# Experts' up products in a fused transformer kernel: fp32 products against three single passes of high and low parts

## Chip, cores, metric

One NeuronCore of a Trainium2 chip. The metric is the device time of one launch in microseconds, from the slowest core (here the only one). Engines are named as the profile names them: PE is TensorE (PEld its weight loads), DVE VectorE, ACT ScalarE, POOL GpSimd, SP the engine that issues most DMAs. Line numbers are those of the kernel before.

## What is computed

Six blocks on x of shape (2, 1024, 128), fp32: a routed attention block, a causal attention, the routed block again, a mixture of experts, a linear attention, and the same mixture again. The change touches the two mixtures (each is one "stage" below):

```
xn = x * rsqrt(mean(x*x) + eps) * ln_w
vals, idx = top_k(xn @ Wg + bg, 2);  w = softmax(vals)
for e in 8 experts:                      # W1a, W1b: 128 x 512, W2: 512 x 128
    a = xn @ W1a[e] + b1a[e];  b = xn @ W1b[e] + b1b[e]
    out += w[e] * ((silu(a) * b) @ W2[e] + b2[e])
x = x + 0.5 * out
```

## The kernel before

The kernel is written engine by engine, with semaphores. Each engine runs its instructions in the order written, so the order of work is the order of each engine's loop. A producer adds to a semaphore (`then_inc`) and a consumer waits for a count (`wait_ge`); `at(name, i, n)` is the count n within stage i.

**A mixture stage** (the functions `moe` of each engine) first routes: 2,048 tokens with 2 picks each are placed in 23 tiles (`NTILE`) of 256 slots (`TS`), each tile of one expert. The normalised rows are stored to DRAM (`xs`). Then, per tile j:

- SP (lines 370 to 378) loads the expert's record (`raw`, 836 KB: W1a, W1b, W2 and the biases) into one of 6 buffers. Tiles 0 and 1 go first, the rest once tile 0's rows are there; from tile 6 on a load waits until output j-6 is done.
- GpSimd gathers the tile's rows with two indirect DMAs (`gather`, line 486) into one of 4 buffers. The loop of lines 505 to 515 issues the gathers of tile j+3, waits for output j (`y`) and scatters it with two indirect DMAs (line 513).
- TensorE (lines 1694 to 1701) does, in this order, `up(j)`, `rows_in(j+1)`, `down(j-1)`. `rows_in` transposes the two row blocks into PSUM bank 7 (line 1667). `up` makes, for each of 4 slices f of 128 hidden columns, one product with W1a and one with W1b, of 256 columns each (line 1679), into PSUM banks k % 3 and 3 + k % 3; from k = 3 on it waits for `h` of three slices before. `down` makes 8 products of 128 columns (line 1690). An fp32 product is two weight loads and two product records in the profile; each record streams the columns twice.
- ScalarE (lines 1292 to 1304) applies silu with the bias to each slice (line 1301) and, behind the four, copies the next tile's transposed rows out of PSUM, scaled by ln_w (`rows_in`, line 1289).
- VectorE (lines 864 to 868) forms h = (b + bias) * silu (`hidden`, line 840), then for tile j-1 the mixing weights (lines 850 to 853), the bias (line 857) and the scaling (line 861) of the output (`rows_out`).

In the steady tile one of each follows: 16 product records of line 1679, 2 of line 1667, 16 of line 1690.

Elsewhere the change touches the start of the program (lines 308, 309, 1081, 1351, 1752) and two signals of the linear attention (lines 451, 454, 926, 1722). Products on operands in the rounded type F32R, which take one pass, already exist in the routed block: line 1373 multiplies such a high and a low part of the rows (384 columns each) with one-hot matrices, written by VectorE (line 658) and ScalarE (line 1161).

Of the kernel before, what the change touches and what calls it, by code (L numbers as in the profile page):

```python
# [20 lines left out]
P, LOG_P = 128, 7  # L21
B, T, D = 2, 1024, 128
NT = B * T // P
TB = T // P
HALF = 512
NC = B * T // HALF
# [24 lines left out]
E_, F_ = 8, 512  # L51
# [46 lines left out]
    "moe": dict(ms=1, rootms=1, gatep=1, pick=1, rank=1, columns=1, rows=4, slots=1, index=2, counts=1, passed=4, gap=1, expgap=1, mix=1, table=1,  # L98
                stored_rows=16 * NC, xtp=NTILE, xt=NTILE, up=NTILE * FT, silu=NTILE * FT, h=NTILE * FT,
                down=NTILE, sum=NTILE, y=NTILE, ysum=NC),  # L100
# [3 lines left out]
def build(nc, a, out, n_sub, start=0):  # L104
    ctx = ExitStack()
    with ctx:
# [66 lines left out]
        def rounded(name, at_word, shape):  # L173
# [74 lines left out]
        v |= carve([("iota", P // 2), ("E", PICKS * COLS // 2)], wv[:, :])  # L248
        v |= carve([("raw", WSLOT * EW), ("xt", XSLOT * HT * ROW), ("xT", 2 * TS),
                    ("sl", 3 * TS), ("hT", 2 * FT * TS), ("y", YSLOT * HT * D), ("apart", 4096), ("yf", NT * 2 * D)])  # L250
        lg, eq_, re_ = (v[k].rearrange("p (t e) -> p t e", t=NT) for k in ("lg", "eq", "re"))
# [16 lines left out]
        xt = v["xt"].rearrange("p (i h w) -> p i h w", i=XSLOT, h=HT)  # L268
        xTt = v["xT"].rearrange("p (i n) -> p i n", i=2)
        sl = v["sl"].rearrange("p (i n) -> p i n", i=3)  # L270
# [34 lines left out]
        def _(sp):  # L305
            for t in range(4):
                sp.dma_start(X[:, 4 * t:4 * t + 4, :], a["x"][:, 4 * t:4 * t + 4, :]).then_inc(sem(f"chunk_in{t}"), 16)
            sp.dma_start(consts[:, :], a["consts"]).then_inc(sem("const_in"), 16)
            sp.dma_start(wr[:, :], a["wr"]).then_inc(sem("wr_in"), 16)
            for n in ("wq", "wk", "wv", "wout", "nullk", "nulltok"):  # L310
# [95 lines left out]
        def _(pool):  # L406
# [41 lines left out]
            def lin(i):  # L448
                if i:
                    pool.wait_ge(sem("x_done"), i)  # L450
                nc.gpsimd.memset(lV[:, :, D:D + 1], 1.0).then_inc(sem("ones", i), 1)
                pool.wait_ge(sem("smallw_in"), 48)
                pool.wait_ge(*at("xn", i, NT))
                nc.gpsimd.tensor_tensor(X[:, :, :], X[:, :, :],
                                        linc[:, LC_BP:LC_BP + D].unsqueeze(1).broadcast_to([P, NT, D]), ALU.add
                                        ).then_inc(sem("bias", i), 1)

# [69 lines left out]
        def _(dve):  # L527
# [239 lines left out]
            def moe(i):  # L767
# [65 lines left out]
                dve.wait_ge(*at("index", i, 2))  # L833

                def hidden(j):
# [45 lines left out]
            def lin(i):  # L881
# [44 lines left out]
                dve.wait_ge(*at("bias", i, 1))  # L926
                for c in range(NC):
# [151 lines left out]
            def setup():  # L1079

                dve.wait_ge(sem("const_in"), 16)
# [27 lines left out]
        def _(act):  # L1109
# [166 lines left out]
            def moe(i):  # L1276
                before = kinds[:i].count("moe")
                act.wait_ge(sem("smallw_in"), 48)
                layer_norm(i)
                preload(ACT.Exp)  # L1280
                act.wait_ge(*at("gap", i, 1))
                nc.scalar.activation(gw[:, 1, :], gw[:, 0, :], ACT.Exp).then_inc(sem("expgap", i), 1)
                preload(ACT.Silu)

                def rows_in(j):
                    act.wait_ge(*at("xtp", i, j + 1))
                    if j >= 2:
                        act.wait_ge(*at("up", i, FT * (j - 1)))
                    nc.scalar.activation(xTt[:, j % 2, :], ps[:, 7, 0:TS], ACT.Copy, scale=moec[:, MC_LNW:MC_LNW + 1]
                                         ).then_inc(sem("xt", i), 1)  # L1290

                rows_in(0)
                for j in range(NTILE):
                    slot, n = (before * NTILE + j) % WSLOT, (before * NTILE + j) // WSLOT
# [31 lines left out]
        def _(pe):  # L1326
# [21 lines left out]
            def ffn(i):  # L1348
                normalising(i, 14)
                transposes(i)  # L1350
                pe.wait_ge(sem("wr_in"), 16)
                for c in range(NC):
# [274 lines left out]
            def moe(i):  # L1627
# [33 lines left out]
                def rows_in(j):  # L1661
                    slot, n = (before * NTILE + j) % XSLOT, (before * NTILE + j) // XSLOT
                    pe.wait_ge(sem(f"xt_in{slot}"), 16 * HT * (n + 1))
                    if j:
                        pe.wait_ge(*at("xt", i, j))
                    for h in range(HT):
                        ins = nc.tensor.transpose(ps[:, 7, P * h:P * (h + 1)], xt[:, slot, h, 0:D], ident)
                    ins.then_inc(sem("xtp", i), 1)

                def up(j):  # L1670
                    slot, n = (before * NTILE + j) % WSLOT, (before * NTILE + j) // WSLOT
# [31 lines left out]
            def lin(i):  # L1703
# [18 lines left out]
                pe.wait_ge(*at("ones", i, 1))  # L1722
                pe.wait_ge(*at("krelu", i, NC))
# [27 lines left out]

            pe.wait_ge(sem("const_in"), 16)
            for i, kind in enumerate(kinds):
# [107 lines left out]
```

## Time and profile before

| | |
|---|---|
| median of 3 runs | 967.31 us (965.48 to 968.43) |
| the profiled execution | 967.05 us, of which span 965.2 us |
| mean granted clock of TensorE | 0.871 of full speed |
| busy, share of span | PE 75%, PEld 56%, DVE 56%, ACT 41%, POOL 36% |
| stage one, first up product to last down product | 569.8 to 702.3 us |
| stage two | 808.2 to 943.3 us |

The span runs from the first to the last instruction of the profiled execution; its own time is 1.85 us longer. Every row quoted below is from this one execution. Durations stand in microseconds where the row says us, and in ns where it says ns. A bracket at the end of a timeline row gives how long the engine sat idle before, and what ended the wait; "issue" means that the profile shows nothing that it waited for. A row that holds several instructions gives the time from the start of the first to the end of the last. Two instructions of one engine can overlap in their records.

### The profile page before, as it was taken

The page shows a single profiled execution, that of the slowest core. Times are in us where ns is not written, and L with a number is a line of the kernel's source. Part 1 is how long each engine was busy: PE and PEld are TensorE (multiplying, and loading weights), DVE is VectorE, ACT ScalarE, POOL GpSimd, SP SyncE. Part 2 cuts the span into 40 slices and gives each one's busy share as a digit, 9 for nine tenths or more (in the row PEclk, how much of TensorE's full clock was granted, in tenths as well). Part 3 has the DMA queues.
Part 4 walks back from the last instruction along what each step waited for, and adds up shares of the span by engine and source line. Part 5 has one row for each costly group of instructions (what it writes and reads, how often), then busy time and mean ns, then how long its engine had stood idle before and what let it go on. Part 6 is the DMA issues. An engine that isn't in the chain of part 4 may idle for free.

```text
span 965.2 us, 13712 instructions
## 1 busy us (share of the span) xinstructions
PE 719.5 (75%) x4902; PEld 537.0 (56%) x4908; DVE 538.2 (56%) x1503; ACT 393.1 (41%) x697; POOL 345.9 (36%) x376
## 2 busy tenths in 40 slices
PE   3059798716999997129898769999927677999990
PEld 3046587311222225026588758998826575899880
DVE  6996666860111116897675645555555873555452
ACT  2044340535999993225340214344406022343330
POOL 2163111311323222136020145777531023677643
PEclk9569899856999998759999679999968877999995
DMA  7000000299600000000000165667230016666714
GB/s 265 0 1 1 1 1 8 68 173 206 90 1 1 2 1 2 0 0 1 1 1 5 39 219 176 217 192 205 61 98 1 1 45 235 185 198 222 190 33 141
DMA packets 33887, 79.29 MB, mean 82 GB/s; under 512 B 5192, under 2 KB 19784, under 8 KB 33304
## 3 DMA queue, kind: packets, MB, share of 16 engines
q1 hardware_dynamic: 27928, 66.21, 23.9%
q0 software_dynamic: 5888, 12.16, 5.3%
q8 instruction: 41, 0.67, 0.3%
q14 instruction: 30, 0.25, 0.1%
HBM read 62.47 MB, written 15.50 MB: 81 GB/s over the span
## 4 chain that ended last, share of the span: by engine, by line
PE 53%; DVE 22%; DMA 8%; issue 6%; ACT 6%; POOL 2%; SPq 1%; ACTq 0%; DVEq 0%; POOLq 0%
PE ps L1679 14%; PE ps L1690 8%; PE ps L1596 4%; ACT arena L1270 4%; PE ps L1373 3%; PE ps L1498 3%; DMA arena<-xs,wq 3%; DMA arena<-scr_k 3%; DVE arena L610 2%; DVE arena L615 2%; PE ps L1579 2%; PE ps L1469 2%; PE ps L1443 2%; PE ps L1480 2%; DVE wk L818 2%
## 5 line engine op out<-in xcount | busy, mean ns | idle before, releaser
L1679 PE MATMUL ps<-arena 128*128 128x256 f32 x736 | 170.6, 386 | 2.8 <-issue 1.5
L1679 PEld LDWEIGHTS ps<-arena 128*128 128x128 f32 x736 | 139.0, 194 | 21.5 <-issue 3.7
L1301 ACT ACTIVATE arena<-ps,arena 128x256 f32<-128x256 f32 x184 | 87.3, 474 | 150.6 <-PE ps L1679 79.1
L1270 ACT ACTIVATE arena<-ps 128x512 f32<-128x512 f32 (+3 forms) x192 | 138.2, 827 | 16.7 <-PE ps L1579 15.4
L840 DVE SCALAR_TENSOR_TENSOR arena<-ps,arena 128x256 f32<-128x256 f32 x184 | 88.9, 483 | 92.3 <-ACT arena L1301 92.3
L513 POOL DMA_INDIRECT yd<-arena,wq x92 | 90.9, 989 | 77.3 <-DVE arena L861 62.5
L486 POOL DMA_INDIRECT arena<-xs,wq x92 | 89.7, 975 | 42.0 <-issue 18.9
L1690 PE MATMUL ps<-arena 128*128 128x128 f32 x736 | 91.1, 278 | 2.2 <-DVE arena L861 2.2
L1690 PEld LDWEIGHTS ps<-arena 128*128 128x128 f32 x736 | 87.1, 194 | 2.7 <-issue 2.6
L475 POOL TENSOR_SCALAR_AFFINE_SELECT arena<-arena 128x512 f32<-128x512 f32 x64 | 40.8, 637 | 128.2 <-ACT arena L1270 128.2
L1596 PE MATMUL ps<-arena 128*32 128x512 f32 (+3 forms) x768 | 83.8, 502 | 2.4 <-DVE arena L1066 1.6
L1337 PE MATMUL ps<-consts 128*128 128x128 f32 x302 | 52.4, 353 | 40.5 <-DVE wq L877 18.0
L1337 PEld LDWEIGHTS ps<-consts 128*128 128x128 f32 x302 | 50.3, 264 | 41.7 <-DVE wq L877 18.2
L1061 DVE COPY arena<-ps 128x512 f32<-128x512 f32 x16 | 11.1, 692 | 111.6 <-PE ps L1596 111.6
L1579 PE MATMUL ps<-arena 51*128 51x512 bf16 (+3 forms) x384 | 53.9, 338 | 23.8 <-DMA arena<-scr_k 17.8
L1579 PEld LDWEIGHTS ps<-arena 51*128 51x128 bf16 x384 | 14.3, 94 | 84.5 <-ACT arena L1270 56.5
L431 POOL TENSOR_TENSOR arena<-consts,arena 128x256 f32<-128x256 f32 x32 | 32.8, 1061 | 59.7 <-DVE arena L652 59.7
L1361 PE MATMUL ps<-identb,arena 128*128 128x128 bf16 x8 | 1.2, 306 | 70.9 <-DVE arena L650 70.9
L445 POOL TENSOR_TENSOR arena<-arena 128x520 f32<-128x520 f32 x16 | 16.9, 1057 | 88.4 <-DVE arena L727 88.4
L494 POOL TENSOR_SCALAR wq<-wq 128x23 f32<-128x23 f32 x16 | 8.3, 541 | 105.3 <-DVE wq L804 105.3
L1123 ACT ACTIVATE rt<-rt 128x16 f32<-128x16 f32 (+1 forms) x7 | 1.5, 214 | 104.9 <-DVE rt L579 104.9
L857 DVE TENSOR_TENSOR arena<-ps,arena 128x256 f32<-128x256 f32 x46 | 19.5, 424 | 43.6 <-PE ps L1690 43.6
(245 smaller groups left out, 1263.6 us busy)
## 6 DMA issues: line engine op xcount, KB each, us to landing
arena<-in_wall SPq DMA_DIRECT2D x46, 836.0 KB, 4.6
arena<-yd SPq DMA_DIRECT2D x8, 512.0 KB, 5.4
arena<-scr_q SPq DMA_DIRECT2D x4, 768.0 KB, 14.5
arena<-scr_k SPq DMA_DIRECT2D x4, 768.0 KB, 19.6
xs<-Xn SPq DMA_DIRECT2D x8, 260.0 KB, 4.6
scr_q<-arena SPq DMA_DIRECT2D x4, 384.0 KB, 6.3
scr_k<-arena SPq DMA_DIRECT2D x4, 384.0 KB, 4.7
arena<-xs,wq POOLq DMA_INDIRECT x92, 3.1
```

Of the source, the lines that this page charges most:

```text
L431: nc.gpsimd.tensor_tensor(KD[:, t % 8], iota1[:, 0:NK].unsqueeze(1).broadcast_to([P, G, NK]), posT[:, jj, 32 * c + G:32 * c + 2 * G].unsqu ...
L475: nc.gpsimd.affine_select(out=blk, in_=blk, pattern=[[0, HG], [1, P]], compare_op=ALU.is_ge, fill=0.0, base=0, channel_multiplier=-1).then ...
L486: nc.gpsimd.indirect_dma_start(out=xt[:, slot, h, :], out_offset=None, in_=xs, in_offset=bass.IndirectOffsetOnAxis(ap=tokidx[:, HT * j + h ...
L513: nc.gpsimd.indirect_dma_start(out=yd, out_offset=bass.IndirectOffsetOnAxis(ap=dest[:, HT * j + h:HT * j + h + 1], axis=0), in_=y_[:, slot ...
L840: nc.vector.scalar_tensor_tensor(out=hT[:, j % 2, f, :], in0=ps[:, 3 + k % 3, 0:TS], scalar=raw[:, slot, EW_BB + f:EW_BB + f + 1], in1=sl[ ...
L1270: nc.scalar.activation(Pa[:, s_ % 3, 2 * u:2 * u + 2, 0:n], ps[:, 2 * w:2 * w + 2, 0:n], ACT.Exp, scale=AD ** -0.5).then_inc(sem("exp", i), 1)
L1301: nc.scalar.activation(sl[:, k % 3, :], ps[:, k % 3, 0:TS], ACT.Silu, bias=raw[:, slot, EW_BA + f:EW_BA + f + 1]).then_inc(sem("silu", i), 1)
L1337: mm(ps[:, bank, 0:P], ident, ident, start=True, stop=True)
L1579: ins = mm(ps[:, 2 * (k % 3) + par, 0:n], Ks[64 * par:64 * par + R_ALL, h2, T * b + P * kt:T * b + P * (kt + 1)], Qs[64 * par:64 * par + R ...
L1596: ins = mm(ps[32 * j:32 * j + 32, 6 + u % 2, q0:HALF], Va[:, TB * b + kt, VW * h:VW * h + 32], Pa[:, s_ % 3, j, 0:HALF - q0], start=(kt == ...
L1679: ins = mm(ps[:, bank, 0:TS], raw[:, slot, w + P * f:w + P * (f + 1)], xTt[:, j % 2, :], start=True, stop=True)
L1690: ins = mm(ps[:, 6, D * h:D * (h + 1)], hT[:, j % 2, f, P * h:P * (h + 1)], raw[:, slot, EW_2 + D * f:EW_2 + D * (f + 1)], start=(f == 0), ...
```

## The change

The up products no longer take fp32 operands. Rows x and weights w are each split on the chip into a high part in the type F32R and a low part, what is left. A product is then three accumulated products of one pass: wh xh + wh xl + wl xh. `rows_high` and `weights_high` make the high parts on ScalarE, `rows_low` and `weights_low` the low ones on VectorE; the weights of tile j+1 are split slice by slice between the silus and `h` of tile j, W1a's and W1b's slice in one instruction of 2 x 128 columns. TensorE waits per slice for `wl`, and per tile for `xl`. ScalarE now waits for the weights' DMA, one tile ahead. The parts have two buffers each; a spacer in SBUF goes.

```diff
+def rows_low(j):                                     # VectorE
+    dve.wait_ge(*at("xh", i, j + 1))
+    if j >= 2:
+        dve.wait_ge(*at("up", i, FT * (j - 1)))
+    nc.vector.scalar_tensor_tensor(out=xl[:, j % 2, :], in0=ps[:, 7, 0:TS], scalar=moec[:, MC_LNW:MC_LNW + 1],
+                                   in1=xh[:, j % 2, :].bitcast(F32), op0=ALU.mult, op1=ALU.subtract
+                                   ).then_inc(sem("xl", i), 1)
+def weights_low(j, f):                               # VectorE
+    dve.wait_ge(*at("wh", i, FT * j + f + 1))
+    if j >= 2 and f == 0:
+        dve.wait_ge(*at("up", i, FT * (j - 1)))
+    nc.vector.tensor_tensor(wl[:, j % 2, :, part], w_up[:, slot, :, part], wh[:, j % 2, :, part].bitcast(F32),
+                            ALU.subtract).then_inc(sem("wl", i), 1)
+for f in range(FT):
+    weights_low(0, f)
+rows_low(0)
 def hidden(j):
     for f in range(FT):
...
+        if j + 1 < NTILE:
+            weights_low(j + 1, f)
 for j in range(NTILE + 1):
     if j < NTILE:
         hidden(j)
+    if j + 1 < NTILE:
+        rows_low(j + 1)
     if j:
         rows_out(j - 1)
```

```diff
-def rows_in(j):                                      # ScalarE
+def rows_high(j):
     act.wait_ge(*at("xtp", i, j + 1))
...
-    nc.scalar.activation(xTt[:, j % 2, :], ps[:, 7, 0:TS], ACT.Copy, scale=moec[:, MC_LNW:MC_LNW + 1]
+    nc.scalar.activation(xh[:, j % 2, :], ps[:, 7, 0:TS], ACT.Copy, scale=moec[:, MC_LNW:MC_LNW + 1]
+def weights_high(j, f):
+    if f == 0:
+        act.wait_ge(sem(f"w_in{slot}"), 16 * (n + 1))
+        if j >= 2:
+            act.wait_ge(*at("up", i, FT * (j - 1)))
+    nc.scalar.activation(wh[:, j % 2, :, P * f:P * (f + 1)], w_up[:, slot, :, P * f:P * (f + 1)], ACT.Copy
+                         ).then_inc(sem("wh", i), 1)
-rows_in(0)
+for f in range(FT):
+    weights_high(0, f)
+rows_high(0)
 for j in range(NTILE):
-    act.wait_ge(sem(f"w_in{slot}"), 16 * (n + 1))
     for f in range(FT):
...
+        if j + 1 < NTILE:
+            weights_high(j + 1, f)
     if j + 1 < NTILE:
-        rows_in(j + 1)
+        rows_high(j + 1)
```

```diff
 def rows_in(j):                                      # TensorE
     if j:
-        pe.wait_ge(*at("xt", i, j))
+        pe.wait_ge(*at("xl", i, j))
...
 def up(j):
-    pe.wait_ge(sem(f"w_in{slot}"), 16 * (n + 1))
-    pe.wait_ge(*at("xt", i, j + 1))
+    pe.wait_ge(*at("xl", i, j + 1))
     for f in range(FT):
         k = FT * j + f
+        pe.wait_ge(*at("wl", i, k + 1))
         if k >= 3:
             pe.wait_ge(*at("h", i, k - 2))
-        for bank, w in ((k % 3, EW_A), (3 + k % 3, EW_B)):
-            ins = mm(ps[:, bank, 0:TS], raw[:, slot, w + P * f:w + P * (f + 1)], xTt[:, j % 2, :],
-                     start=True, stop=True)
+        for half in range(2):
+            part = (slice(None), j % 2, half, slice(P * f, P * (f + 1)))
+            for n, (w, x) in enumerate(((wh, xh), (wh, xl), (wl, xh))):
+                ins = mm(ps[:, 3 * half + k % 3, 0:TS], w[part], x[:, j % 2, :], start=n == 0, stop=n == 2)
         ins.then_inc(sem("up", i), 1)
```

The rest merges semaphores: the router weights' DMA (line 309) counts on the signal of the constants, so that VectorE's set-up (line 1081) and TensorE's start (line 1752) wait for 32 instead of 16 and line 1351 goes; and the signals of lines 451 and 454 become one, waited for at 1 and 2 in lines 1722 and 926.

## Rows read from the trace of the kernel before

**Rows 1.** the profile page: the span, and the costliest lines of the chain of waits

```profile
span 965.2 us, 13712 instructions
...
PE ps L1679 14%; PE ps L1690 8%; PE ps L1596 4%; ACT arena L1270 4%; PE ps L1373 3%; PE ps L1498 3%; DMA arena<-xs,wq 3%; DMA arena<-scr_k 3%; DVE arena L610 2%; DVE arena L615 2%; PE ps L1579 2%; PE ps L1469 2%; PE ps L1443 2%; PE ps L1480 2%; DVE wk L818 2%
```

**Rows 2.** timeline of a steady tile, stage one: start us, us, engine, line, operation

```profile
626.61 3.62 PE L1679 MATMUL ps<-arena 128*128 128x256 f32 x16
...
630.26 0.47 ACT L1301 ACTIVATE arena<-ps,arena 128x256 f32<-128x256 f32 x1 [0.39 <-PE ps L1679]
630.28 1.95 PE L1690 MATMUL ps<-arena 128*128 128x128 f32 x16
...
630.64 0.47 ACT L1289 ACTIVATE arena<-ps,moec 128x256 f32<-128x256 f32 x1
630.77 0.48 DVE L840 SCALAR_TENSOR_TENSOR arena<-ps,arena 128x256 f32<-128x256 f32 x1 [0.38 <-ACT arena L1301]
631.17 0.15 DVE L850 TENSOR_TENSOR wq<-wq,arena 128x2 f32<-128x2 f32 x1
...
632.07 3.62 PE L1679 MATMUL ps<-arena 128*128 128x256 f32 x16
...
632.78 0.42 DVE L861 TENSOR_TENSOR arena<-arena,wq 128x256 f32<-128x256 f32 x1
633.18 0.47 ACT L1301 ACTIVATE arena<-ps,arena 128x256 f32<-128x256 f32 x1 [2.08 <-issue]
633.49 0.99 POOL L513 DMA_INDIRECT yd<-arena,wq  x1 [0.61 <-DVE arena L861]
```

**Rows 3.** window 593 to 697: PE, PEld, DVE, ACT, POOL busy, clock, DMA

```profile
593.00:697.00 104.00, 103.29 (x636) 92.99 (x635) 57.34 (x166) 42.53 (x93) 71.02 (x73) 1.00 0.59 174
```

**Rows 4.** timeline of GpSimd in stage one, one tile

```profile
655.45 1.00 POOL L513 DMA_INDIRECT yd<-arena,wq  x1 [0.61 <-DVE arena L861]
...
659.34 0.96 POOL L486 DMA_INDIRECT arena<-xs,wq  x1 [0.31 <-issue]
660.91 1.00 POOL L513 DMA_INDIRECT yd<-arena,wq  x1 [0.61 <-DVE arena L861]
```

**Rows 5.** timeline of TensorE, one-pass products of line 1373 at full clock

```profile
434.29 0.51 PE L1373 MATMUL ps<-S,xn_high 128*128 128x384 f32 x2
...
435.33 0.51 PE L1373 MATMUL ps<-S,xn_low 128*128 128x384 f32 x2
```

**Rows 6.** timeline of ScalarE, a 256-element operation and its follower

```profile
187.48 0.42 ACT L1220 ACTIVATE arena<-arena 128x256 f32<-128x256 f32 x1 [0.90 <-POOL arena L469]
187.80 0.26 ACT L1221 ACTIVATE arena<-ps 128x128 f32<-128x128 f32 x1
```

**Rows 7.** line 1161 on ScalarE: duration ns min/median/max

```profile
L1161 ACT ACTIVATE S<-arena,warm x32: 491/493/496, 59.1 to 443.6; 128x256 fp32r<-128x256 f32 x32
```

**Rows 8.** timeline, the first rows of stage one and their first product

```profile
569.16 0.47 ACT L1289 ACTIVATE arena<-ps,moec 128x256 f32<-128x256 f32 x1 [18.11 <-PE ps L1667]
...
569.78 5.38 PE L1679 MATMUL ps<-arena 128*128 128x256 f32 x16 [0.66 <-ACT arena L1289]
```

**Rows 9.** gathers of line 486 issued between 597 and 665

```profile
DMA to landing us min/median/max: 2.5/2.9/3.7
```

**Rows 10.** timeline of the program's start

```profile
16.08 1.96 PE L1354 MATMUL ps<-XT,wr 128*32 128x512 f32 x8
...
20.64 0.17 DVE L1089 TENSOR_TENSOR bound<-attw 128x8 f32<-128x8 f32 x1 [3.55 <-DMA attw<-in_attw]
```

**Rows 11.** timeline, line 861 beside a gather's issue

```profile
587.50 0.96 POOL L486 DMA_INDIRECT arena<-xs,wq  x1 [0.30 <-issue]
587.86 0.42 DVE L861 TENSOR_TENSOR arena<-arena,wq 128x256 f32<-128x256 f32 x1
```

**Rows 12.** line 658 on VectorE: duration ns min/median/max

```profile
L658 DVE TENSOR_TENSOR S<-consts,arena x32: 691/1096/1101, 56.5 to 441.3; 128x512 fp32r<-128x512 f32 x32
```

**Rows 13.** chain of waits, late in stage one: start us, us, what

```profile
670.25 4.50 DMA arena<-xs,wq
```

More of the change, by code:

```diff
@@ L98 @@
     "moe": dict(ms=1, rootms=1, gatep=1, pick=1, rank=1, columns=1, rows=4, slots=1, index=2, counts=1, passed=4, gap=1, expgap=1, mix=1, table=1,
-                stored_rows=16 * NC, xtp=NTILE, xt=NTILE, up=NTILE * FT, silu=NTILE * FT, h=NTILE * FT,
+                stored_rows=16 * NC, xtp=NTILE, xh=NTILE, xl=NTILE, wh=NTILE * FT, wl=NTILE * FT, up=NTILE * FT, silu=NTILE * FT, h=NTILE * FT,
                 down=NTILE, sum=NTILE, y=NTILE, ysum=NC),
@@ L248, in build @@
         v |= carve([("iota", P // 2), ("E", PICKS * COLS // 2)], wv[:, :])
-        v |= carve([("raw", WSLOT * EW), ("xt", XSLOT * HT * ROW), ("xT", 2 * TS),
-                    ("sl", 3 * TS), ("hT", 2 * FT * TS), ("y", YSLOT * HT * D), ("apart", 4096), ("yf", NT * 2 * D)])
+        v |= carve([("raw", WSLOT * EW), ("xt", XSLOT * HT * ROW), ("xh", 2 * TS), ("xl", 2 * TS), ("wh", 2 * 2 * F_), ("wl", 2 * 2 * F_),
+                    ("sl", 3 * TS), ("hT", 2 * FT * TS), ("y", YSLOT * HT * D), ("yf", NT * 2 * D)])
+        xh, xl = (rounded(n, carve.at[n], [P, 2, TS]) for n in ("xh", "xl"))
+        wh, wl = (rounded(n, carve.at[n], [P, 2, 2, F_]) for n in ("wh", "wl"))
         lg, eq_, re_ = (v[k].rearrange("p (t e) -> p t e", t=NT) for k in ("lg", "eq", "re"))
@@ L268, in build @@
         xt = v["xt"].rearrange("p (i h w) -> p i h w", i=XSLOT, h=HT)
-        xTt = v["xT"].rearrange("p (i n) -> p i n", i=2)
+        w_up = raw[:, :, EW_A:EW_A + 2 * F_].rearrange("p i (k w) -> p i k w", k=2)
         sl = v["sl"].rearrange("p (i n) -> p i n", i=3)
@@ L308, in _ @@
             sp.dma_start(consts[:, :], a["consts"]).then_inc(sem("const_in"), 16)
-            sp.dma_start(wr[:, :], a["wr"]).then_inc(sem("wr_in"), 16)
+            sp.dma_start(wr[:, :], a["wr"]).then_inc(sem("const_in"), 16)
             for n in ("wq", "wk", "wv", "wout", "nullk", "nulltok"):
@@ L450, in lin @@
                     pool.wait_ge(sem("x_done"), i)
-                nc.gpsimd.memset(lV[:, :, D:D + 1], 1.0).then_inc(sem("ones", i), 1)
+                nc.gpsimd.memset(lV[:, :, D:D + 1], 1.0).then_inc(sem("ones_bias", i), 1)
                 pool.wait_ge(sem("smallw_in"), 48)
@@ L455, in lin @@
                                         linc[:, LC_BP:LC_BP + D].unsqueeze(1).broadcast_to([P, NT, D]), ALU.add
-                                        ).then_inc(sem("bias", i), 1)
+                                        ).then_inc(sem("ones_bias", i), 1)
             def attn(i):
@@ L833, in moe @@
                 dve.wait_ge(*at("index", i, 2))
+                def rows_low(j):
[6 more added lines that the diff above has]
+                def weights_low(j, f):
+                    slot = (before * NTILE + j) % WSLOT
+                    part = slice(P * f, P * (f + 1))
+                    dve.wait_ge(*at("wh", i, FT * j + f + 1))
[6 more added lines that the diff above has]
+                rows_low(0)
                 def hidden(j):
@@ L925, in lin @@
                     nc.vector.tensor_tensor(loc[:, sl_], loc[:, sl_], ps[:, 4 + c, :], ALU.add).then_inc(sem("sum", i), 1)
-                dve.wait_ge(*at("bias", i, 1))
+                dve.wait_ge(*at("ones_bias", i, 2))
                 for c in range(NC):
@@ L1079, in setup @@
             def setup():
-                dve.wait_ge(sem("const_in"), 16)
+                dve.wait_ge(sem("const_in"), 32)
                 nc.vector.memset(onezero[:, 0, :], 1.0)
@@ L1288, in rows_in @@
                         act.wait_ge(*at("up", i, FT * (j - 1)))
-                    nc.scalar.activation(xTt[:, j % 2, :], ps[:, 7, 0:TS], ACT.Copy, scale=moec[:, MC_LNW:MC_LNW + 1]
-                                         ).then_inc(sem("xt", i), 1)
-                rows_in(0)
+                    nc.scalar.activation(xh[:, j % 2, :], ps[:, 7, 0:TS], ACT.Copy, scale=moec[:, MC_LNW:MC_LNW + 1]
+                                         ).then_inc(sem("xh", i), 1)
+                def weights_high(j, f):
+                    slot, n = (before * NTILE + j) % WSLOT, (before * NTILE + j) // WSLOT
+                    if f == 0:
[7 more added lines that the diff above has]
+                rows_high(0)
                 for j in range(NTILE):
-                    slot, n = (before * NTILE + j) % WSLOT, (before * NTILE + j) // WSLOT
-                    act.wait_ge(sem(f"w_in{slot}"), 16 * (n + 1))
+                    slot = (before * NTILE + j) % WSLOT
                     for f in range(FT):
@@ L1670, in up @@
                 def up(j):
-                    slot, n = (before * NTILE + j) % WSLOT, (before * NTILE + j) // WSLOT
-                    pe.wait_ge(sem(f"w_in{slot}"), 16 * (n + 1))
-                    pe.wait_ge(*at("xt", i, j + 1))
+                    pe.wait_ge(*at("xl", i, j + 1))
                     for f in range(FT):
                         k = FT * j + f
+                        pe.wait_ge(*at("wl", i, k + 1))
                         if k >= 3:
                             pe.wait_ge(*at("h", i, k - 2))
-                        for bank, w in ((k % 3, EW_A), (3 + k % 3, EW_B)):
-                            ins = mm(ps[:, bank, 0:TS], raw[:, slot, w + P * f:w + P * (f + 1)], xTt[:, j % 2, :],
-                                     start=True, stop=True)
+                        for half in range(2):
+                            part = (slice(None), j % 2, half, slice(P * f, P * (f + 1)))
+                            for n, (w, x) in enumerate(((wh, xh), (wh, xl), (wl, xh))):
+                                ins = mm(ps[:, 3 * half + k % 3, 0:TS], w[part], x[:, j % 2, :], start=n == 0, stop=n == 2)
                         ins.then_inc(sem("up", i), 1)
@@ L1721, in lin @@
                        ).then_inc(sem("lqp", i), 1)
-                pe.wait_ge(*at("ones", i, 1))
+                pe.wait_ge(*at("ones_bias", i, 1))
                 pe.wait_ge(*at("krelu", i, NC))
@@ L1750, in lin @@
                     ins.then_inc(sem("lproj", i), 1)
-            pe.wait_ge(sem("const_in"), 16)
+            pe.wait_ge(sem("const_in"), 32)
             for i, kind in enumerate(kinds):
```

1 line of the change is left out of this document (removed).

## The prediction

> **What bounds the kernel now.** I read the page first. Its chain of waits gives 14% and 8% of the span to the expert stages' up and down products (lines 1679 and 1690), its two largest entries [rows 1]. So the question is one tile's period, repeated 23 times in each of two stages. The timeline of a steady tile shows it: the up products start at 626.61 and again at 632.07, so a tile takes 5.46 us, made of 3.45 for the 16 up passes, 0.22 for the transposes and 1.79 for the down products, with no gap [rows 2]. The window view confirms it: over 104 us of stage one TensorE is busy for 103.29 at a granted clock of 1.00, its 2.4 GHz level [rows 3]. ScalarE and VectorE only follow.
>
> GpSimd is the one to notice. It issues two scatters and two gathers a tile; four starts in a row are 3.89 us apart, 1.30 each, so four need 5.18 us, and GpSimd waits only 0.3 us more per tile (0.61, of which 0.30 also stands between issues with no wait) for the scaled output of line 861 [rows 4]. It stands 5% below the present bound.
>
> **TensorE.** A tile's up products are 8 fp32 products, 16 records of 216 ns (3.45 / 16) that stream 256 columns twice each. They become 24 passes of 256 columns. The only one-pass products of this type in the trace are 384 wide: six of them (three lines of two) start within 1.04 us, 173 ns each, at the upper clock [rows 5]; 384 columns at 2.4 GHz are 160 ns, so a pass has 13 ns on top. A 256-column pass is then 107 + 13 = 120 ns. The bounds are 112 ns (a down pass, which streams 2 x 128 columns: 1.79 us over 16) [rows 2] and 173 ns (all of the 384-wide one). With 120 ns one f step takes p = 0.72 us instead of 0.86, the up products 2.88 instead of 3.45, and TensorE's own tile 4.89 us.
>
> **ScalarE.** Per tile it gains four copies of 2 x 128 weight columns (high part). An SBUF-to-SBUF ScalarE operation of 256 elements is followed 0.33 us after its start by the next one [rows 6]; one that writes the rounded type, with a bias operand, lasts 493 ns, the upper bound [rows 7]. A silu is followed 0.38 us after its start by the next operation [rows 2]. So one f step is about 0.71 us on ScalarE: just under p.
>
> **VectorE.** Per tile it gains four subtractions (low weights) and one scaled subtraction (low rows). Line 840 lasts 484 ns, but the next operation starts 0.40 us after it, so 0.08 overlaps [rows 2]; line 861, also 256 elements from SBUF, lasts 0.42, so a weights subtraction should hold the engine 0.34. One f step: d = 0.74 us. Bounds: 0.74, and 0.91 if nothing overlaps any more (0.48 + 0.42). The low rows cost 0.48, since the products wait for their end.
>
> **The new dependency loop.** A first up product of the next tile now waits for: silu of f = 0 (p + 0.25 after the tile's start; at present 633.18 - 632.07 - 0.86 = 0.25), line 840 0.51 later, four steps d on VectorE, the low rows 0.48, and the way back to TensorE, 0.15 (line 1289 ends at 569.63, the product starts at 569.78 [rows 8]). Sum: 0.97 + 0.51 + 2.96 + 0.48 + 0.15 = 5.07 us. The high rows do not come later: silu of f = 3 at 2.16 after the first, then 0.38, 0.33 and 0.47, in all 3.37 with the hand-over, against VectorE's 3.47. So engines alone would give 5.07 a tile.
>
> **What comes late next: the gathers.** With four row buffers, the gather of tile j+4 stands behind the scatter of tile j on GpSimd. Line 861 ends at 633.20, 0.29 later starts the scatter, 3.89 later the second gather starts [rows 2, 4]; it lands after 2.5 to 3.7 us [rows 9]. From transposes j+4 to output j+4 it is now 2.06 + 2 x 5.46 + 1.13 = 14.1 us (first number: gap and down products; last: line 861 ends 1.13 after up products start). So four tiles need 18.3 us + landing; 4 x 5.46 = 21.8 leaves room for landings of 3.6. After the change the same sum is 4.18 + 2.06 + 2 x 5.07 + 1.13 = 17.5 + landing: 5.0 to 5.3 us a tile, 5.2 at 3.3. GpSimd's own 5.18 lies in the same place. I take 5.20.
>
> **Sum.** 22 steps between 23 tiles, two stages, 5.46 - 5.20 = 0.26 each: 11.4 us. The last tile's up products, with no split of a next tile behind them, save 0.57 a stage: 1.1. Ahead of tile 0 the low rows add 0.5 to the chain; its faster products give that back, and GpSimd's first scatter stands still anyway: 0. Splitting tile 0's weights runs on idle engines while gathers land; if the cover failed it would cost 4 x 0.42 = 1.7 a stage. Against the profiled execution of 967.05 us (span 965.2, 0.3 under the median of 967.31): 967.05 - 12.5 = 954.5.
>
> **Parts at no cost.** The consts signal now also counts the router weights, queued right behind. A later arrival would delay set-up and the first transposes, but VectorE then waits until 20.64 for attention weights, while the router products start at 16.08 [rows 10]; without that cover it is one 16 KB transfer, below 1 us. ScalarE's weight wait moves one tile ahead (silus of the tile in hand stand behind it); six buffers load tiles earlier, so it should find them there. Merging the two GpSimd signals of the linear attention keeps their order. The new buffers take the place of a spacer and add no transfer.
>
> **A rule against the change.** Line 861 has two SBUF inputs and ran from 587.86 while a gather was being issued from 587.50; both kept their usual 0.42 and 0.96 us [rows 11]. But line 658, with two SBUF inputs beside a GpSimd tensor operation, goes from 691 to 1,096 ns [rows 12]. The Trainium skill, "SBUF — State Buffer", section "Who interferes with whom", says that a VectorE instruction with two SBUF inputs contends with a GpSimd instruction that reads SBUF, as the indirect DMAs do for their indices; the overlap above does not show it. By that rule the sum would be the third rival's.
>
> **Rivals.**
> 1. *Slower: VectorE is the bound.* The overlap of 0.08 an operation is seen where the next one has nothing to wait for; now every operation of the f loop waits for a silu or a copy. If it goes, d = 0.91 and the loop is 5.75: +0.29 x 44 = +13, 980 us. It decides from d = 0.84 on. For: 0.71, 0.72 and 0.74 lie so close that each step can wait for another. Against: line 850 also follows a wait and overlaps. 0.15.
> 2. *No change: gathers hold the tile.* Landings of 4.2 to 4.5, as one late in stage one [rows 13], would set 5.4 to 5.5: about 966. Against: the steady stretch has at most 3.7 [rows 9]. 0.15.
> 3. *Slower: port contention.* Weight subtractions lengthened by line 658's 0.40 give d = 1.14, a tile of 6.67, +53: 1,020. 0.07.
> 4. *Slower: a narrow pass is not cheaper than a wide one.* 173 ns: TensorE alone 4 x 1.04 + 2.01 = 6.17, +31: 998. This is also where the change would fail to do what it says. 0.05.
>
> **How the numbers follow.** The forecast case (0.58) spans 949 (5.07 a tile, nothing else holding: -18) to 963 (5.38, landings of 4.0). The range, 946 to 981, adds rivals 1 and 2 and leaves out rivals 3 and 4 (0.12) and a little at the low end. About 0.3% (2.9 us) is what a measurement of this kernel can tell from no change: faster 0.58, same 0.15, slower 0.27.
>
> **What would show it.** Up products near 2.9 us a tile at clock 1.00; tile starts 5.1 to 5.3 apart; TensorE with a gap of 0.2 to 0.4 before each tile's first product, ended by the low rows; GpSimd with almost no idle time but the 0.3 between issues. Wrong if tile starts are over 5.46 apart (then see whether VectorE's f step is over 0.84), if the weights subtraction lasts well over 0.42, if passes start over 140 ns apart, or if the clock leaves 1.00 in the steady stretch.

## The result: 1.9% slower, and the profile after

The changed kernel takes 983.06 us (median of 10 runs, 980.12 to 986.66) against 965.86 for the kernel before (10 runs). The ratio is 1.0187, 95% interval 1.0162 to 1.0213. The prediction was 954.5 us and faster. The profiled execution of the changed kernel took 974.16 us and is one of its fastest, so it shows the causes, but some 9 us less of them than the median has. Line numbers from here on are those of the changed kernel: 1719 up products, 1706 transposes, 1729 down products, 1338 silu, 1325 high weights, 863 h, 851 low weights, 841 low rows, 886 scaling, 488 gathers, 515 scatters.

The page: span and busy times of the engines, then the chain of waits by line.

```profile
span 972.4 us, 15118 instructions
...
PE 697.5 (72%) x5270; PEld 535.8 (55%) x5276; DVE 608.2 (63%) x1733; ACT 442.8 (46%) x881; POOL 353.6 (36%) x376
...
POOL yd L515 6%; DMA arena<-xs,wq 6%; POOL arena L488 5%; PE ps L1635 4%; ACT arena L1297 4%; PE ps L1729 3%; PE ps L1412 3%; PE ps L1537 3%; DMA arena<-scr_k 3%; DVE arena L612 2%; DVE arena L617 2%; PE ps L1719 2%; PE ps L1618 2%; PE ps L1508 2%; PE ps L1482 2%
```

In [rows 1] the chain ran through the up and down products with 14% and 8%. Now its first entries are GpSimd's scatters, the gathers' DMAs and GpSimd's gathers, 17% together, and the down products hold 3%. TensorE is busy for 697.5 us instead of 719.5, yet the span grew by 7.2. What TensorE saved, it waits.

What was costed came out. The timeline of TensorE in a tile: two neighbouring passes and the tile's first silu.

```profile
621.07 0.28 PE L1719 MATMUL ps<-xl,wh 128*128 128x256 f32 x1
...
621.19 0.28 PE L1719 MATMUL ps<-xh,wl 128*128 128x256 f32 x1
...
621.87 0.47 ACT L1338 ACTIVATE arena<-ps,arena 128x256 f32<-128x256 f32 x1 [2.02 <-PE ps L1719]
```

Passes start 0.12 us apart, as taken from the 384-wide ones; only the second pass of each tile starts 0.20 to 0.22 after the first. From the groups of instructions (busy us in all, mean ns of one, idle before):

```profile
L515 POOL DMA_INDIRECT yd<-arena,wq x92 | 96.5, 1049 | 82.3 <-DVE arena L886 61.2
...
L488 POOL DMA_INDIRECT arena<-xs,wq x92 | 91.8, 998 | 42.0 <-issue 27.1
...
L1325 ACT ACTIVATE wh<-arena 128x256 fp32r<-128x256 f32 x184 | 74.4, 407 | 23.2 <-DMA arena<-in_wall 23.2
...
L851 DVE TENSOR_TENSOR wl<-arena,wh 128x256 fp32r<-128x256 f32 x184 | 75.7, 414 | 0.1
```

High weights last 407 ns and low weights 414, neither lengthened. But GpSimd's scatters went from 989 to 1,049 ns and its gathers from 975 to 998. Two rows of the timeline show where that comes from, and four where it does not (line 851 is the weights subtraction, line 863 the product h, which has one tensor operand in SBUF and one in PSUM and writes as many columns):

```profile
600.94 0.42 DVE L851 TENSOR_TENSOR wl<-arena,wh 128x256 fp32r<-128x256 f32 x1
...
601.00 1.22 POOL L515 DMA_INDIRECT yd<-arena,wq  x1 [0.30 <-issue]
```

```profile
622.76 1.00 POOL L515 DMA_INDIRECT yd<-arena,wq  x1 [0.30 <-issue]
622.77 0.44 DVE L851 TENSOR_TENSOR wl<-arena,wh 128x256 fp32r<-128x256 f32 x1
```

```profile
586.86 0.48 DVE L863 SCALAR_TENSOR_TENSOR arena<-ps,arena 128x256 f32<-128x256 f32 x1
587.00 0.98 POOL L515 DMA_INDIRECT yd<-arena,wq  x1 [0.30 <-issue]
```

At 601.00 a scatter begins while VectorE is 0.06 us into a weights subtraction, and takes 1.22 us. At 622.76 the scatter begins 0.01 us ahead of the subtraction and takes 1.00, while the subtraction takes 0.44 instead of 0.41. The one that comes second is lengthened, and GpSimd the more the earlier in the subtraction it comes: in the traces of this and the other kernels, scatters that begin 0.13 and 0.16 us into one take 1.14 and 1.11, one that begins 0.31 into one 0.985. At 587.00 a scatter begins 0.14 us into h and keeps 0.98. This is so throughout the execution: the 32 scatters that begin in the first 0.2 us of a weights subtraction take 1.09 to 1.25 us, 1.16 on average, and the 18 that begin in the first 0.2 us of h take 0.985 to 1.00. With the subtractions one behind the other through most of the tile, GpSimd often comes second.

The other row to read is the fifth tile of stage one. Timeline: the second gather of tile 4, a weight load of SP, tile 4's transposes.

```profile
584.43 0.96 POOL L488 DMA_INDIRECT arena<-xs,wq  x1 [0.30 <-issue]
...
585.09 0.33 SPq L379 DMA_DIRECT2D arena<-in_wall  x1
...
590.46 0.53 PE L1706 MATMUL ps<-consts,arena 128*128 128x128 f32 x2 [4.17 <-DMA arena<-xs,wq]
```

The 836 KB weight load is issued 0.66 us behind the gather, and the gather's rows are there only 6.03 us after its start. In the kernel before, tile 4's gather started at 587.50 and its transposes at 591.56, 4.06 later, with the weight load issued at 589.03, which is 1.53 us behind the gather. In the changed kernel TensorE stood still for 4.17 us. Over the whole execution (who waited for whom: us in all, times, longest), before and after:

```profile
PE ps L1667 <- DMA arena<-xs,wq: 7.2, 6, 2.1
```

```profile
PE ps L1706 <- DMA arena<-xs,wq: 33.0, 21, 4.3
```

Most of the long waits cost once more. The window view (busy times, clock, DMA) on both sides of the 2.88 us wait at 624 to 626.9, and two passes behind it:

```profile
597.00:626.00 29.00, 25.40 (x212) 24.55 (x210) 24.41 (x75) 17.72 (x48) 22.50 (x22) 1.00 0.70 202
626.00:631.00 5.00, 4.14 (x25) 4.14 (x26) 1.63 (x6) 0.47 (x1) 1.30 (x2) 0.72 0.44 176
```

```profile
629.80 0.41 PE L1719 MATMUL ps<-xl,wh 128*128 128x256 f32 x1
...
630.01 0.41 PE L1719 MATMUL ps<-xh,wl 128*128 128x256 f32 x1
```

TensorE idled, and its granted clock was 0.72 in the next 5 us; passes start 0.21 us apart, which is 256 columns at 1.2 GHz, and such a tile takes 6.53 us on average instead of 4.97. Five of the six waits of 2.3 us or more were followed by such a tile; the one of 2.79 (tile 19 of stage two) was not, its next step is 4.95.

The transposes of tiles 5, 6, 7, 10 and 11 in TensorE's timeline:

```profile
597.01 0.38 PE L1706 MATMUL ps<-consts,arena 128*128 128x128 f32 x2
...
603.15 0.44 PE L1706 MATMUL ps<-consts,arena 128*128 128x128 f32 x2 [1.00 <-DMA arena<-xs,wq]
...
608.09 0.38 PE L1706 MATMUL ps<-consts,arena 128*128 128x128 f32 x2
...
626.86 0.44 PE L1706 MATMUL ps<-consts,arena 128*128 128x128 f32 x2 [2.88 <-DMA arena<-xs,wq]
...
633.37 0.38 PE L1706 MATMUL ps<-consts,arena 128*128 128x128 f32 x2
```

From tile 5 to 6 it is 6.14 us, with a wait of 1.00 at its end; from 6 to 7, with none, 4.94; from 10 to 11, behind the wait of 2.88, 6.51.

The sum over both stages, from the first transposes to the last: 123.0 + 125.6 = 248.6 us before, 132.2 + 130.0 = 262.2 after, so +13.6. Tiles that nothing delays are 4.97 us apart instead of 5.46: 44 x 0.49 = -21.6. Waits for gathers: 33.0 - 7.2 = +25.8. Five tiles at the lower clock, 1.56 each, less the 1.7 that the kernel before had once (a step of 7.16 behind its wait of 2.10): +6.1. These give +10.3. The other 3.3 lie in small delays: 0.12 to 0.17 us more around each wait (the step to tile 6, for one, is 4.97 + 1.00 of wait + 0.17), and up to 0.28 at tiles for which the profile shows a wait below 0.12 us or none (the step to tile 8 is 5.16). Outside the two stages this execution was 6.4 us shorter, part of it ahead of stage one, where the kernels do the same; hence only 7.2 in the span.

### The profile page after: what moved, and what is told of

Same layout as the page of the kernel before. It is cut to its first block, busy times and chain, and to the rows that moved or that the text cites. A ratio compares the mean times of both kernels' runs of the same rounds, so it can differ in the third digit from the quotient of the medians.

```text
span 972.4 us, 15118 instructions
## 1 busy us (share of the span) xinstructions
PE 697.5 (72%) x5270; PEld 535.8 (55%) x5276; DVE 608.2 (63%) x1733; ACT 442.8 (46%) x881; POOL 353.6 (36%) x376
## 4 chain that ended last, share of the span: by engine, by line
PE 35%; DVE 24%; POOL 12%; DMA 11%; issue 9%; ACT 7%; SPq 1%; DVEq 0%; ACTq 0%; POOLq 0%
POOL yd L515 6%; DMA arena<-xs,wq 6%; POOL arena L488 5%; PE ps L1635 4%; ACT arena L1297 4%; PE ps L1729 3%; PE ps L1412 3%; PE ps L1537 3%; DMA arena<-scr_k 3%; DVE arena L612 2%; DVE arena L617 2%; PE ps L1719 2%; PE ps L1618 2%; PE ps L1508 2%; PE ps L1482 2%
## 5 line engine op out<-in xcount | busy, mean ns | idle before, releaser
L515 POOL DMA_INDIRECT yd<-arena,wq x92 | 96.5, 1049 | 82.3 <-DVE arena L886 61.2
L1719 PE MATMUL ps<-xh,wh 128*128 128x256 f32 x368 | 110.7, 301 | 5.4 <-DVE xl L841 5.4
L1719 PE MATMUL ps<-xl,wh 128*128 128x256 f32 x368 | 106.1, 288 | 0.0
L1719 PE MATMUL ps<-xh,wl 128*128 128x256 f32 x368 | 106.0, 288 | 0.0
L1729 PEld LDWEIGHTS ps<-arena 128*128 128x128 f32 x736 | 91.8, 203 | 2.6 <-issue 2.6
L1325 ACT ACTIVATE wh<-arena 128x256 fp32r<-128x256 f32 x184 | 74.4, 407 | 23.2 <-DMA arena<-in_wall 23.2
L1719 PEld LDWEIGHTS ps<-xh,wh 128*128 128x128 f32 x368 | 73.0, 198 | 6.5 <-DVE xl L841 6.3
L851 DVE TENSOR_TENSOR wl<-arena,wh 128x256 fp32r<-128x256 f32 x184 | 75.7, 414 | 0.1
L1719 PEld LDWEIGHTS ps<-xl,wh 128*128 128x128 f32 x368 | 72.8, 198 | 0.0
L1719 PEld LDWEIGHTS ps<-xh,wl 128*128 128x128 f32 x368 | 72.5, 197 | 0.0
## 6 DMA issues: line engine op xcount, KB each, us to landing
arena<-scr_q SPq DMA_DIRECT2D x4, 768.0 KB, 13.6
```

The source lines that it names most:

```text
L515: nc.gpsimd.indirect_dma_start(out=yd, out_offset=bass.IndirectOffsetOnAxis(ap=dest[:, HT * j + h:HT * j + h + 1], axis=0), in_=y_[:, slot ...
L851: nc.vector.tensor_tensor(wl[:, j % 2, :, part], w_up[:, slot, :, part], wh[:, j % 2, :, part].bitcast(F32), ALU.subtract).then_inc(sem("w ...
L1325: nc.scalar.activation(wh[:, j % 2, :, P * f:P * (f + 1)], w_up[:, slot, :, P * f:P * (f + 1)], ACT.Copy).then_inc(sem("wh", i), 1)
L1719: ins = mm(ps[:, 3 * half + k % 3, 0:TS], w[part], x[:, j % 2, :], start=n == 0, stop=n == 2)
L1729: ins = mm(ps[:, 6, D * h:D * (h + 1)], hT[:, j % 2, f, P * h:P * (h + 1)], raw[:, slot, EW_2 + D * f:EW_2 + D * (f + 1)], start=(f == 0), ...
```

## The experiments

Each is the changed kernel with one edit, if nothing else is said; with five or six row buffers two semaphores are merged with others as well, to have those that the buffers need. Ratios are to the kernel before in the same series of runs. Theory G: gathers come too late for TensorE. Theory P: GpSimd is slowed by VectorE at the SBUF. Theory V: the loop over VectorE and ScalarE is longer than reckoned.

**Six row buffers.** The semaphores of the identity copy and of the routing table's load were merged with existing ones, at the same places.

```diff
-WSLOT, XSLOT, YSLOT, EARLY = 6, 4, 3, 2
+WSLOT, XSLOT, YSLOT, EARLY = 6, 6, 3, 2
```

> The change with six row buffers instead of four (gathers run five tiles ahead). Theory G (late landings of the gathers are what stops TensorE, because GpSimd has no slack and only four buffers lie between it and the transposes): the waits of 1 to 4 us ahead of the transposes go, tile period 5.2, about 955 to 962 us. Theory P (GpSimd's own issue time, lengthened by VectorE's two-input subtractions, sets the period): more buffers do not raise a rate, 975 or more. Theory V (VectorE's or ScalarE's loop): 980 as before.

Measured: 940.87 us, ratio 0.974 (0.970 to 0.979), below all three ranges, also that of theory G (955 to 962). Two transposes in the timeline, and the groups of GpSimd:

```profile
610.43 0.38 PE L1705 MATMUL ps<-consts,arena 128*128 128x128 f32 x2
...
615.40 0.38 PE L1705 MATMUL ps<-consts,arena 128*128 128x128 f32 x2
```

```profile
L515 POOL DMA_INDIRECT yd<-arena,wq x92 | 96.1, 1045 | 42.9 <-issue 24.1 <-DVE arena L885 18.8
L488 POOL DMA_INDIRECT arena<-xs,wq x92 | 93.2, 1013 | 42.0 <-issue 26.8 <-DVE wq L832 14.6 <-PE ps L1705 0.6
```

Tiles are 4.97 us apart, 17 times in a row (tiles 2 to 18), and GpSimd is as slow as before (1,045 and 1,013 ns). So theory V falls: engines and loop can hold 4.97. Theory P falls in its form that GpSimd's rate sets the period at once. And what stops TensorE is the missing reserve: the second gather of tile 6 starts 11.6 us ahead of its transposes, that of tile 18 still 6.5: the reserve falls by 0.43 us a tile.

**Weight loads made small.**

```diff
+w = EW if j < WSLOT else 64
-sp.dma_start(raw[:, slot, :], ...)
+sp.dma_start(raw[:, slot, 0:w], ...)
```

> The change, but from tile 6 of a stage on the weight load fetches 64 instead of 1672 columns (the tiles then use the weights that lie in the buffer: fresh weights are left out). Theory G, in the form that the 836 KB weight load gets in front of the gather: gathers land in 2.5 to 3 us, stalls ahead of the transposes go from tile 6 on, 953 to 962 us. If the gather is late for another reason (behind the scatters in its own queue), landings stay at 4 to 6 us and the time at 975 to 985. Theory P or V: 975 to 985.

Measured: 964.64 us, 0.997 (0.994 to 1.000). The gather of tile 4 again starts with a load right behind it, now a small one:

```profile
584.20 0.96 POOL L489 DMA_INDIRECT arena<-xs,wq  x1 [0.30 <-issue]
...
587.88 0.44 PE L1707 MATMUL ps<-consts,arena 128*128 128x128 f32 x2 [1.83 <-DMA arena<-xs,wq]
```

3.68 us instead of 6.03. That the large load issued behind the gather made tile 4's late is shown. But waits of 0.1 to 1.8 us remain at most tiles, 25.4 us in all against 33.0, and the time misses the range.

**Weight subtraction with one SBUF input.**

```diff
-nc.vector.tensor_tensor(wl[...part], w_up[...part], wh[...part].bitcast(F32), ALU.subtract)
+nc.vector.tensor_reduce(wl[...one column], wh[...part].bitcast(F32), AX.X, ALU.max)
-((wh, xh), (wh, xl), (wl, xh))
+((wh, xh), (wh, xl), (wh, xh))
```

> The change, but the weight subtraction on VectorE is a reduction with one SBUF input of the same 256 elements, and the third product uses the high weights (the low weights' part of the result is left out). Theory P: GpSimd's indirect DMAs return from 1.05 to 0.98 us, and most of the loss goes, 960 to 968. Theory G: GpSimd gets some 0.1 us a tile back, stalls of the gathers remain, 975 to 982. Theory V: unchanged 983.

Measured: 965.76 us, 0.999 (0.996 to 1.002). The groups:

```profile
L515 POOL DMA_INDIRECT yd<-arena,wq x92 | 90.8, 987 | 77.1 <-DVE arena L886 57.3 <-issue 19.8
L488 POOL DMA_INDIRECT arena<-xs,wq x92 | 89.8, 976 | 42.0 <-issue 25.9 <-DVE wq L833 14.6 <-PE ps L1706 1.5
...
L851 DVE TENSOR_REDUCE wl<-wh 128x2 fp32r<-128x256 f32 x184 | 75.1, 411 | 1.0 <-ACT wh L1325 1.0
```

The reduction holds VectorE as long as the subtraction did (411 ns), and GpSimd is back at 987 and 976 ns, the values of the kernel before. The time is the one that theory P gave (960 to 968); theory G alone (975 to 982) missed. The reduction also writes one column of each slice instead of 128, so this run alone does not tell the second input from the writing. The scatters that begin in h do: h writes all 256 columns, and they keep their time. GpSimd's own time falls by only 184 x 0.042 = 7.7 us, the kernel by 17: a gather that comes late costs a wait and, behind a long one, the clock. Late gathers remain here too: the waits are 25.3 us, the longest 3.6.

**Weight load held back until the gather has landed.**

```diff
 sp.wait_ge(*at("y", i, j - WSLOT + 1))
+g = before * NTILE + j - WSLOT + 4
+sp.wait_ge(sem(f"xt_in{g % XSLOT}"), 16 * HT * (g // XSLOT + 1))
```

> The change, with the weight load of tile j+6 issued only when the gather of tile j+4 has landed as well. Theory G in the form of the weight load overtaking the gather: landings fall to about 3 us, tile period 5.2, 955 to 963 us. If late landings have another source: 980 to 985, or more as weights come later. Theory P or V: 980 to 985.

Measured: 978.77 us, 1.011 (1.002 to 1.020): a miss. Timelines of GpSimd (second gather of tile 11) and TensorE (its transposes):

```profile
624.61 0.97 POOL L490 DMA_INDIRECT arena<-xs,wq  x1 [0.30 <-issue]
```

```profile
629.09 0.44 PE L1708 MATMUL ps<-consts,arena 128*128 128x128 f32 x2 [0.87 <-DMA arena<-xs,wq]
```

The 6 us of tile 4 are gone (3.54), but up to tile 18 almost every tile's gather now needs 3.6 to 4.7 us, here 4.48, and the tiles are 5.5 to 6.3 apart. Each load is issued some 0.7 to 1.4 us ahead of the next second gather (loads at 605.75, 611.45 and 617.69; second gathers at 606.76, 612.66 and 618.43): started behind one gather, it runs beside the next. Moving the collision does not remove it.

**The kernel before with six row buffers** (the same edit of one line).

> The kernel before, with six row buffers instead of four and nothing else changed. If the buffers alone brought the gain of the changed kernel with six of them (26 us), this one gains about the same, 940 to 945. Theory G: the kernel before waits little for its gathers (its tiles stand 5.46 us apart, TensorE's own time), so only its few stalls go (about 2 us in stage one, 5 in stage two): 957 to 962 us, tile period 5.46.

Measured: 960.00 us, 0.991 (0.988 to 0.995), as expected; transposes 5.46 us apart through the whole stage. The buffers bring 0.9% to the old products, and buffers and change together 2.6%. With six buffers on both sides the change is thus worth 1.7%, some 16 to 19 us (960.00 - 940.87 are medians of two series of runs).

**Six row buffers and one SBUF input.**

> Six row buffers, and the weight subtraction replaced by a reduction with one SBUF input (the low weights' part of the result is left out). The contention on GpSimd goes (issue times 0.98 us). Theory: with six buffers TensorE does not wait for gathers, so GpSimd's rate no longer matters: tile period 4.97 unchanged, 936 to 942 us. If GpSimd's rate still counts: 930 or less.

Measured: 933.65 us, 0.964 (0.960 to 0.969), between the two expectations. Transposes are 4.94 us apart:

```profile
620.18 0.38 PE L1705 MATMUL ps<-consts,arena 128*128 128x128 f32 x2
...
625.12 0.38 PE L1705 MATMUL ps<-consts,arena 128*128 128x128 f32 x2
```

The reserve falls by 0.26 us a tile instead of 0.43. Of the 7.2 us below six buffers alone, 1.3 lie in the tile period (44 x 0.03) and about 2.9 in tiles that took longer there (tile 1 of stage two 7.06 against 5.98, and tiles 19 and 20); the rest lies outside the two stages. In two of those tiles with six buffers alone TensorE still waited (0.85 and 0.29 us) for gathers that came 7.0 and 6.4 us after their start, more than the reserve, by then some 6.1; with one SBUF input it is still 8.6 there. So GpSimd's rate counts a little even with six buffers.

**fp32 products, with all splits kept.**

```diff
-for n, (w, x) in enumerate(((wh, xh), (wh, xl), (wl, xh))):
-    ins = mm(..., w[part], x[:, j % 2, :], start=n == 0, stop=n == 2)
+ins = mm(..., w_up[slot, half, slice f], xh[:, j % 2, :].bitcast(F32), start=True, stop=True)
```

> The change with four row buffers and all its splits and waits, but the up products go back to single fp32 products of the whole weights with the high rows (the low rows' part of the result is left out). This undoes the gain on TensorE and keeps the work on ScalarE and VectorE. Theory: TensorE's own 5.46 us a tile is the period again, GpSimd (5.2 to 5.4) has slack, gathers come in phase: 964 to 972 us. If the splits on VectorE were a bound by themselves: 980 or more.

Measured: 970.88 us, 1.003 (1.001 to 1.006); tiles 5.53 apart. The splits by themselves cost little (0.07 us a tile), and GpSimd stands at 992 and 978 ns although every subtraction is there. At this pace its issues begin ahead of a subtraction or, but for four of 184, 0.26 us into it or later, where it costs 0.03 us or nothing. So the contention comes from the splits at the faster pace, not from the splits alone.

**Five row buffers.**

> The change with five row buffers instead of four. Theory: the reserve of gathered tiles shrinks by about 0.4 us a tile (5.4 on GpSimd against 4.97), so one more buffer (5 us) carries some 12 tiles before stalls begin: 948 to 962 us, between the 983 of four and the 941 of six. If a buffer count only shifted the phase of the DMAs, no order by count: 970 to 985.

Measured: 949.59 us, 0.982 (0.977 to 0.986). In stage one tiles 2 to 15 are 4.93 to 5.09 apart; the first wait comes at tile 16 (0.40 us), and at tile 18 one of 2.93:

```profile
661.67 0.69 PE L1705 MATMUL ps<-consts,arena 128*128 128x128 f32 x2 [2.93 <-DMA arena<-xs,wq]
```

Four, five and six buffers give 983, 950 and 941.

**Six row buffers, one pass of three.**

```diff
-for n, (w, x) in enumerate(((wh, xh), (wh, xl), (wl, xh))):
+ins = mm(..., wh[part], xh[:, j % 2, :], start=True, stop=True)
```

> Six row buffers and only the first of the three passes (wh xh; the two products with low parts are left out, the low parts are still made and waited for). TensorE's own tile falls from 4.9 to some 3.0 us. If the loop over VectorE and ScalarE bounds the tile (silu of f = 0 comes p + 0.25 after the start, then four VectorE steps): p from 0.72 to 0.24 shortens the tile from 4.97 to 4.5, which GpSimd's 5.2 to 5.4 then overruns once the reserve of gathered tiles is used up: 930 to 940 us, first ten tiles 4.5 apart. If TensorE alone bounded it: tiles far below 4.5 at first.

Measured: 930.87 us, 0.962 (0.954 to 0.969), as the first theory gave; the steady tiles:

```profile
610.02 0.38 PE L1705 MATMUL ps<-consts,arena 128*128 128x128 f32 x2
...
614.58 0.38 PE L1705 MATMUL ps<-consts,arena 128*128 128x128 f32 x2
```

4.56 us. Of the up products 16 passes a tile are gone, 1.9 us, yet the tile is only 0.41 shorter. The window view of 609 to 640 (busy times of PE, PEld, DVE, ACT, POOL, clock, DMA), six buffers alone and then this kernel:

```profile
609.00:640.00 31.00, 31.00 (x264) 30.89 (x263) 28.62 (x88) 20.97 (x58) 24.01 (x23) 1.00 0.69 216
```

```profile
609.00:640.00 31.00, 22.21 (x163) 19.83 (x164) 29.79 (x93) 21.61 (x62) 23.71 (x24) 0.98 0.76 232
```

TensorE drops from 31.00 to 22.21 us, VectorE rises to 29.79 of 31.00: here the loop over VectorE sets the tile. That loop begins with the products of one f step, which are 4 x 0.12 = 0.48 shorter; with them back it would be 5.04. For the kernel with all passes the trace of six buffers alone tells more: the low rows of a tile, and its first pass.

```profile
621.83 0.48 DVE L840 SCALAR_TENSOR_TENSOR xl<-ps,moec,xh 128x256 fp32r<-128x256 f32 x1
...
622.37 0.39 PE L1718 MATMUL ps<-xh,wh 128*128 128x256 f32 x1
```

The first pass starts 0.055 us after the low rows' end, and it does so in every tile from 2 to 18 of both stages. VectorE has no gap from the tile's first h (623.89) to the end of the next low rows (627.29), and waits only ahead of that h, for the silu. So the loop closes through VectorE and makes the 4.97. TensorE is close behind: in the change with four buffers, where a wait has put TensorE 0.51 us behind the low rows, the next tile follows after 4.94 (tile 6 to tile 7), not 4.97.

**Both suspected costs removed, four buffers** (the edits of the second and third experiment together).

> Four row buffers as in the change, but both suspected costs taken away at once: the weight subtraction reads one SBUF input (low weights' part left out) and the weight loads from tile 6 on fetch 64 columns (fresh weights left out). Each alone gave about 965. If the two together are what the prediction missed, this lands where the prediction did: tile period 5.2, 950 to 958 us. If gathers still come late with both gone (lags over 3 us): 960 to 966.

Measured: 953.70 us, 0.984 (0.977 to 0.990). Waits for gathers in this trace:

```profile
PE ps L1707 <- DMA arena<-xs,wq: 17.4, 21, 1.6
```

Half of the 33.0 us of the change is left. With the two costs gone, the four-buffer kernel lands 0.8 us from the predicted time. That it comes so close is in part luck: tiles were expected 5.2 apart, and are 4.93 to 6.74 apart, 5.43 on average, and TensorE still waits at some 20 of them for gathers that come 2.6 to 4.2 us after their start.

**Six row buffers, two subtractions moved behind the low rows.** In `hidden` only f = 0 and 1 call `weights_low(j + 1, f)`; the other two follow `rows_low(j + 1)`.

> Six row buffers, nothing left out; of the next tile's four weight subtractions the last two come behind the low rows instead of ahead of them. If VectorE's loop bounds the tile at 4.97, this takes it off the path and TensorE's own 4.88 to 4.93 is left: 1 to 4 us below the 941 of six buffers alone, 937 to 940. If the period is already TensorE's: 941 unchanged.

Measured: 946.13 us, 0.978 (0.974 to 0.983): slower than six buffers alone by its median, a miss. The two intervals overlap (0.974 to 0.983, 0.970 to 0.979); that it is slower rests on the tiles' period, 5.15 against 4.97. VectorE's timeline shows why (scaling of the old tile, then the first h of the new one):

```profile
624.99 0.46 DVE L885 TENSOR_TENSOR arena<-arena,wq 128x256 f32<-128x256 f32 x1
625.38 0.47 DVE L862 SCALAR_TENSOR_TENSOR arena<-ps,arena 128x256 f32<-128x256 f32 x1
```

The tile's first products start earlier, but VectorE comes to the first h only when it is through with the old tile's output; the silu for it had been ready since 625.03 (624.56 + 0.47). TensorE then waits for that h ahead of f = 3, and tiles are 5.15 apart. In the window of 609 to 640 VectorE is busy for 28.10 us of 31.00 here and for 28.62 with six buffers alone: there was little idle time for a new order to use, and this one put an old tile's work ahead of a new tile's.

The fastest complete kernel is the change with six row buffers: 940.87 us, 2.6% below the kernel before.

## Why the prediction was wrong, step by step

- *TensorE* held, but for 0.1 us: 120 ns a pass, and 2.98 us of up products instead of 2.88, as the second pass of each tile starts 0.10 later than the others. Its own tile is 4.94 (4.89 reckoned). The clock is 1.00 where no long wait goes before.
- *ScalarE, VectorE and the loop* held within 0.1: 5.07 reckoned, 4.97 measured with six buffers, and the loop is what sets it. Rival 1 (no overlap any more) did not come, though its 980 us lies near the 983 measured; rival 4 did not either.
- *"What comes late next: the gathers"* is the step that failed, in both of its terms. It took GpSimd's 5.18 us from the trace of before; measured are 5.15 to 5.56 us from one second gather to the next where GpSimd had no idle time, 5.32 on average of 24, since a scatter or gather that begins early in a two-input subtraction is lengthened. And it took the landings (2.5 to 3.7) from a steady state in which the weight load nearly always came 2.0 to 2.4 us behind the second gather. That place is set by the output of line 886; when TensorE became faster and GpSimd fell behind it, the load came right behind the gather: 6.03 us, and 5.4 to 6.2 at four more tiles, with the load 0.65 to 1.55 behind. The load's place does not explain every late one: loads 1.2 to 1.3 behind go with landings of 2.6 and of 5.4 us in one execution. And the trace of before held a warning outside the stretch of [rows 9]: the gather that starts at 908.29, with its load at the usual 2.04, was there for the transposes only 5.87 us later, behind the longest wait of 2.10. Rival 2 named late gathers, but with landings of 4.2 to 4.5, GpSimd at its old pace and the clock at 1.00, so it ended at 966.
- *The clock* was put at 1.00 throughout. It fell behind five of the long waits, which, less the one time before, is +6.1 us of the +13.6 in the two stages of the profiled execution.
- *The rule against the change* got a chance of 0.07, on one overlap [rows 11] in which GpSimd had begun first. The Trainium skill, "SBUF — State Buffer", section "Who interferes with whom", says that such a pair contends and that the order of issue decides who has to wait. The trace agrees with both (1.22 us when GpSimd comes second, 1.00 when first, 987 ns on average without a second SBUF input), though in the steady tiles GpSimd does not pay the whole rest of the subtraction (0.26 us where 0.38 of it were left). Rival 3 priced the contention on VectorE (+0.40 a subtraction, 1,020 us), whose instructions stayed at 414 ns. It was GpSimd that paid.
- *The size* follows: both terms together are worth 29 us (983.06 against 953.70 with both removed, in two series of runs whose kernels before lie 0.7 us apart). Each alone brought 17 to 18 back, so they add up less than fully: both feed on the same reserve of four buffers, as far as the waits show (33.0 us, 25.4 and 25.3 with one removed, 17.4 with both).

What stays open: why the changed kernel's executions spread from 974 to 987 us, what makes gathers late that have no load close behind them, and how many packets of the gather the weight load overtakes; no run here shows the DMA engines' order of work. That the low clock follows from the waits is read from the windows, no run separates it.

## What to carry to other kernels

When an edit makes the bounding engine faster, the slack of every loop that runs beside it has to be reckoned anew: here a prefetch with 0.3 us of slack a tile turned into the bound, and one more buffer was worth more (33 us) than the edit itself. A landing time from a steady state holds only for that state's phase against the large loads. And an overlap seen harmless in one order says nothing of the other order.

## What the runs showed of the hardware

- An indirect DMA of GpSimd that begins while VectorE reads two SBUF operands takes up to 1.25 us instead of 0.94 to 1.00, the less the later it begins, and nothing more from 0.31 us into a subtraction of 0.41; beside an instruction with one SBUF operand it keeps its time. One gather at the start of a stage, in the seam between two such subtractions, took 1.43.
- A gather of 128 rows of 520 bytes, issued 0.66 us ahead of an 836 KB load, was there after 6.03 us; with a 32 KB load in its place after 3.68.
- After 2.88 us without work TensorE's granted clock fell to its 1.2 GHz level for part of the next tile (0.72 over 5.00 us is 2.8 us at the lower level, if all the rest was at the upper). In the same execution it was 1.00 in the windows behind waits of 0.84, 1.44 and 1.74 us between tiles, and also behind one of 2.79.
